# Expert layers of one group beside the norms of the next, in a graph layer with a mixture of experts on one core

## What was changed

The table `WHEN` is laid out anew. Seven products (`NORMS`) run at slots 4 to 18 beside the edges of the next group. The 24 expert products (`CHAIN`) run at slots 19 to 56, of which 40 and later are slots 0 and later of the group after that; the mixing products are at slots 21 to 24. A body of the loop therefore holds the edges of one group, products of the group before it, and the last expert products of the group before that. The norm products use banks 6 and 7, the experts banks 4 and 5, and the mixing products bank 0. Expert products wait for one bank at a time, and their matmuls go bank by bank. `x` gets a second tile for the sum, the steps of each engine are counted by two semaphores, some tiles are separated, and the row loads and stores move in the DMA queue.

```diff
+HALVES = 2 * BS
 CHAIN = [f"l{n + 1}_{t - n}" for t in range(NX + 2) for n in range(3) if 0 <= t - n < NX]
-WHEN = {"attnT": 4, "o": 6, "up_0": 9, "up_1": 10, "down": 13, "rowsT": 16, "route": 18, "l1_0": 18, "l1_1": 19, "mixT": 20,
-        "l2_0": 21, "l1_2": 22, "l2_1": 23, "l3_0": 24, "bo_0": 24}
-for _n, _x in enumerate(CHAIN[6:]):
-    WHEN[_x] = 25 + _n * 14 // 18
-    if _n == 1:
-        WHEN["bo_1"] = WHEN[_x]
-PRODUCTS = list(WHEN)
-EXPERTS = [x for x in PRODUCTS if x[0] == "l"]
+WHEN = {"attnT": 4, "o": 6, "up_0": 9, "up_1": 10, "down": 13, "rowsT": 16, "route": 18}
+NORMS = list(WHEN)
+WHEN.update({x: 19 + n * 38 // len(CHAIN) for n, x in enumerate(CHAIN)})
+WHEN.update({"mixT": 21, "bo_0": 23, "bo_1": 24})
+EXPERTS = sorted((x for x in WHEN if x not in NORMS), key=lambda x: WHEN[x])
+PRODUCTS = sorted(WHEN, key=lambda x: WHEN[x])
...
-for _x in EXPERTS:
+for _x in CHAIN:
     ACT_OF[_x] = [_x + "_0", _x + "_1"] if _x[:2] != "l3" else []
-    DVE_OF[_x] = {"l1": [], "l2": [_x + "_lo0", _x + "_lo1"], "l3": [_x + "_add"]}[_x[:2]]
+    DVE_OF[_x] = {"l1": [], "l2": [_x + "_lo0", _x + "_lo1"], "l3": [_x + "_add0", _x + "_add1"]}[_x[:2]]
     POOL_OF[_x] = [_x + "_lo0", _x + "_lo1"] if _x[:2] == "l1" else []
+
+
+class Both:
+
+
+
+    def __init__(self, sems, of):
+        self.norms = Steps(sems[0], [x for p in NORMS for x in of[p]])
+        self.experts = Steps(sems[1], [x for p in EXPERTS for x in of[p]])
+
+    def of(self, name):
+        return self.norms if name in self.norms.names else self.experts
+
+    def at(self, s, name):
+        return self.of(name).sem, self.of(name).at(s, name)
+
+    def sem(self, p):
+        return self.norms.sem if p in NORMS else self.experts.sem
...
+        xa = sb("x_tile", [GN, TG, D], F32)
+        xb = sb("x_sum", [GN, TG, D], F32)
         actT = sb("actT", [128, 2, KC, TT], F16)
-        gnT = sb("gnT", [128, 2, KC, TT], F16)
-        wide = sb("wide", [128, 4, TT], F32)
-
-        rows = wide[0:GN].rearrange("p a b -> p (a b)")[:, 0:TG * D].rearrange("p (g d) -> p g d", g=TG)
+        rowT = sb("rowT", [128, 2, KC, TT], F16)
+        wide_space = sb("wide", [128, TG * D], F32)
+        wide = wide_space[:, 0:KC * TT].rearrange("p (m t) -> p m t", m=KC)
+
+        rows = wide_space[0:GN].rearrange("p (g d) -> p g d", g=TG)
+        wideb = sb("wide_experts", [128, 4, TT], F32)
+        upper = sb("up_parts", [128, 2, 2, KC, TT], F16)
         parts = sb("parts", [128, 4, 2, KC, TT], F16)
         mT = sb("mix_parts", [128, 2, GN], F16)
         st = sb("st", [128, 2 * TG, 6], F32)
...
-        PE = Steps(sem("tensor_steps"), PRODUCTS)
-        AC = Steps(sem("scalar_steps"), [x for p in PRODUCTS for x in ACT_OF[p]])
-        DV = Steps(sem("vector_steps"), [x for p in PRODUCTS for x in DVE_OF[p]])
-        PO = Steps(sem("pool_steps"), [x for p in PRODUCTS for x in POOL_OF[p]])
+        two = lambda n: (sem(n + "_norm_steps"), sem(n + "_expert_steps"))
+        PE, AC, DV, PO = (Both(two(n), of) for n, of in (("tensor", {p: [p] for p in PRODUCTS}), ("scalar", ACT_OF),
+                                                         ("vector", DVE_OF), ("pool", POOL_OF)))
         pQ, pW = (ps[1], ps[2]), ps[3]
-        pair = [t["psum"][:, 4:6, :], t["psum"][:, 6:8, :], t["psum"][:, 0:1, :]]
-
-        PAIR = {"attnT": 0, "o": 1, "up_0": 0, "up_1": 1, "down": 0, "rowsT": 1, "route": 1, "mixT": 2, "bo_0": 2, "bo_1": 2}
-        for n, x in enumerate(CHAIN):
-            PAIR[x] = n % 2
+        norm_bank, expert_bank, mix_bank = t["psum"][:, 6:8, :], t["psum"][:, 4:6, :], t["psum"][:, 0, :]
+        bank_of = lambda p: norm_bank if p in NORMS else expert_bank if p in CHAIN else mix_bank
 
         TAKEN = {"attnT": (DV, "attnT_lo"), "o": (AC, "o_out"), "up_0": (AC, "up_0_1"), "up_1": (AC, "up_1_1"),
                  "down": (DV, "x1"), "rowsT": (DV, "rowsT_lo"), "route": (DV, "logit"), "mixT": (DV, "mixT_lo"),
-                 "bo_0": (DV, "bo_0_add"), "bo_1": (DV, "bo_1_add")}
-        for x in EXPERTS:
-            TAKEN[x] = (DV, x + "_add") if x[:2] == "l3" else (AC, x + "_1")
+                 "bo_0": (DV, "bo_0_add1"), "bo_1": (DV, "bo_1_add1")}
         LOW = {x: DV if x == "o" or x[:2] == "l2" else PO for x in PRODUCTS}
-        adds = ["x1"] + [p + "_add" for p in PRODUCTS if p[:2] in ("l3", "bo")]
+        adds = [p + "_add1" for p in EXPERTS if p[:2] in ("l3", "bo")]
         CW, CQ = RK, 2
 
 
         def wide_of(p):
-            n = 0 if p[:2] == "l1" or p == "up_0" else 2
-            return wide[:, n:n + 2, :]
+            if p[:2] == "up":
+                return wide[:]
+            return wideb[:, 2 * int(p[1]) - 2:2 * int(p[1]), :]
 
         def parts_of(p):
             if p[:2] == "up":
-                return parts[:, int(p[3])]
+                return upper[:, int(p[3])]
             return parts[:, 2 * (int(p[1]) - 1) + int(p[3:]) % 2]
 
-        def schedule(s, edges_step, product, late):
-
-            for b in range(BS):
-                for half in range(2):
-                    if edges_step:
-                        edges_step(b, half)
-                    if product:
-                        for p in PRODUCTS:
-                            if WHEN[p] + late == 2 * b + half:
-                                product(s, p)
-
         def stream(eng, edges_step, product, late):
+
+            def body(edges, now, old):
+
+                for slot in range(HALVES):
+                    if edges is not None:
+                        edges_step(edges, slot // 2, slot % 2)
+                    for p in PRODUCTS:
+                        if WHEN[p] + late == slot and now is not None:
+                            product(now, p)
+                        elif WHEN[p] + late == slot + HALVES and old is not None:
+                            product(old, p)
 
             if general:
                 with eng.Fori(0, NS) as i:
-                    schedule(i, None, product, late)
+                    for p in PRODUCTS:
+                        product(i, p)
                 return
-            schedule(None, lambda b, h: edges_step(0, b, h), None, late)
-            with eng.Fori(0, NS - 2) as i:
-                schedule(i, lambda b, h: edges_step(i + 1, b, h), product, late)
-            schedule(NS - 2, lambda b, h: edges_step(NS - 1, b, h), product, late)
+            body(0, None, None)
+            body(1, 0, None)
+            with eng.Fori(0, NS - 3) as i:
+                body(i + 2, i + 1, i)
+            body(NS - 1, NS - 2, NS - 3)
             for b in range(2):
                 for half in range(2):
                     edges_step(NS, b, half)
-            schedule(NS - 1, None, product, late)
+            body(None, NS - 1, NS - 2)
+            body(None, None, NS - 1)
...
+                        inc(v.tensor_scalar(mixd[:], mix, DESC, None, ALU.mult))
                     elif p[:2] == "bo":
                         h = int(p[3])
                         wait(PE, p)
-                        wait(DV, adds[adds.index(p + "_add") - 1])
-                        inc(v.scalar_tensor_tensor(xt[:, 2 * h:2 * h + 2, :].rearrange("p g d -> p (g d)"), bk[0:GN, 0, :], DESC,
-                                                   xt[:, 2 * h:2 * h + 2, :].rearrange("p g d -> p (g d)"), ALU.mult, ALU.add))
+                        v.wait_ge(stored, 16 * s + 16)
+                        wait(DV, "x1")
+                        inc(v.scalar_tensor_tensor(xb[:, 2 * h:2 * h + 2, :].rearrange("p g d -> p (g d)"), bk[0:GN, :], DESC,
+                                                   xa[:, 2 * h:2 * h + 2, :].rearrange("p g d -> p (g d)"), ALU.mult, ALU.add))
...
@@ -1737,13 +1793,15 @@
                         e = int(p[3:])
                         wait(PE, p)
                         wait(DV, "mix_d")
-                        wait(DV, adds[adds.index(p + "_add") - 1])
+                        wait(DV, adds[adds.index(p + "_add1") - 1])
                         for g in range(TG):
-                            i = v.scalar_tensor_tensor(xt[:, g, :], bk[0:GN, g // 2, (g % 2) * D:(g % 2 + 1) * D],
-                                                       mixd[:, g, e:e + 1], xt[:, g, :], ALU.mult, ALU.add)
-                        inc(i)
-
-                v.sem_inc(DV.sem, 1)
+                            i = v.scalar_tensor_tensor(xb[:, g, :], bk[0:GN, g // 2, (g % 2) * D:(g % 2 + 1) * D],
+                                                       mixd[:, g, e:e + 1], xb[:, g, :], ALU.mult, ALU.add)
+                            if g % 2:
+                                inc(i)
...
                 def product(s, p):
-                    q = PAIR[p]
-                    bk = pair[q]
-                    before = [x for x in PRODUCTS[:PRODUCTS.index(p)] if PAIR[x] == q]
-                    if before:
-                        eng, name = TAKEN[before[-1]]
-                        e.wait_ge(eng.sem, eng.at(s, name))
-                    else:
```

(162 more changed lines are left out.)

40 lines of the change are left out of this document (19 added, 21 removed).

## The program it belongs to

```python
N, E, D, H, R = 5000, 40000, 256, 8, 9       # B = 40 graphs of 125 nodes; 85000 edges with loops; 9 edge types
dh = D // H
h = _layernorm(x)
hn = graph_norm(h, gn1_w, gn1_b, gn1_ms)
# rel_graph_conv: W = einsum(comb, bases); segment_sum((hn @ W)[etype, src], dst) + bias; relu
Q = rel_graph_conv(hn, src, dst, etype, q_bases, q_comb, q_bias).reshape(N, H, dh)
K = rel_graph_conv(hn, src, dst, etype, k_bases, k_comb, k_bias).reshape(N, H, dh)
V = rel_graph_conv(hn, src, dst, etype, v_bases, v_comb, v_bias).reshape(N, H, dh)
score = exp(clip(sum(K[src] * Q[dst], axis=-1, keepdims=True) / sqrt(dh), -10.0, 10.0))
wV = segment_sum(score * V[src], dst, N)
z = segment_sum(score, dst, N)
attn = (wV / (z + 1e-06)).reshape(N, D)
h1 = attn @ O_w + O_b
h2 = graph_norm(h1, gn2_w, gn2_b, gn2_ms)
x = x + relu(h2 @ ffn1_w + ffn1_b) @ ffn2_w + ffn2_b
f = _layernorm(x)
w = softmax(f @ Wr + br)                      # 8 experts
for e in range(8):
    t = relu(bn(f @ W1[e] + b1[e]))
    t = relu(bn(t @ W2[e] + b2[e]))
    x = x + w[:, e:e+1] * (t @ Wo[e] + bo[e])
return x
```

## Baseline

| what | value |
|---|---|
| time, median of 3 runs (lowest to highest) | 3101.28 us (3101.14 to 3115.52) |
| profiled execution, its own time | 3102.97 us |
| its span in the profile | 3101.4 us |
| PE / PE weight load, share of the span | 78% / 57% |
| DVE / ACT / POOL, share of the span | 59% / 33% / 62% |
| mean granted TensorE clock | 0.889 of full speed |

### One profiled run, no edit

The page is one execution under the profiler, slowest core; times in us unless marked ns, Lnnn a source line. Parts: engine busy times, 40 slices in busy tenths (PEclk is TensorE's granted clock), DMA queues, the critical chain, the costliest instruction groups (busy, mean ns, idle before and its releaser), DMA issues.

```text
span 3101.4 us, 47269 instructions
## 1 busy us (share of the span) xinstructions
PE 2431.1 (78%) x15289; PEld 1757.3 (57%) x15289; DVE 1837.9 (59%) x3753; ACT 1018.2 (33%) x1946; POOL 1923.6 (62%) x1945
## 2 busy tenths in 40 slices
PE   3642389898999898963678787979797979797967
PEld 1110378777777777752456565656465656565644
DVE  1778423333333333326787878787878787878743
ACT  1322111111111111112145454545363636353535
POOL 1330477777777777735766676767676767677702
PEclk9665599999999999986789898989898989898989
DMA  5323344444444444436755555555546464655400
GB/s 128 100 72 123 100 120 120 120 120 119 119 119 120 124 119 119 120 118 208 227 152 161 154 160 160 154 164 148 171 140 183 128 182 135 180 144 178 136 15 8
DMA packets 177396, 416.40 MB, mean 134 GB/s; under 512 B 34148, under 2 KB 86492, under 8 KB 176862
## 3 DMA queue, kind: packets, MB, share of 16 engines
q0 software_dynamic: 105792, 315.51, 35.1%
q1 hardware_dynamic: 60556, 78.30, 8.1%
q10 hardware_dynamic: 10946, 21.49, 2.5%
HBM read 382.28 MB, written 34.11 MB: 134 GB/s over the span
## 4 chain that ended last, share of the span: by engine, by line
PE 33%; DVE 11%; issue 5%; ACT 2%; DMA 1%; POOL 1%; DVEq 0%; ACTq 0%; POOLq 0%
PE banks L1789 22%; PE banks L1773 9%; DVE kv_rows L1598 2%; PE banks L1761 2%; DVE score_raw L1631 2%; DMA kv_rows<-kv_table,kv_stage 1%; DVE prod L1624 1%; DVE x_tile L1742 1%; POOL kv_rows L1479 1%; DVE wide L1688 1%; ACT parts L1566 1%; ACT wide L1565 1%; DVE st L1660 0%; PE banks L1811 0%; DVE wide L1713 0%
## 5 line engine op out<-in xcount | busy, mean ns | idle before, releaser
L1479 POOL DMA_INDIRECT kv_rows<-kv_table,kv_stage x800 | 852.6, 1066 | 295.7 <-issue 211.7
L688 POOL DMA_INDIRECT rows<-hn_table,src_stage x800 | 760.0, 950 | 356.1 <-issue 240.3
L807 PE MATMUL banks<-w_parts,agg 128*125 128x384 f16 x4320 | 757.1, 333 | 0.0
L807 PEld LDWEIGHTS banks<-w_parts,agg 128*125 128x125 f16 x4320 | 587.3, 140 | 110.8
L1773 PE MATMUL banks<-kv_rows,hot_node 128*125 128x264 f32 x1600 | 443.9, 425 | 125.8 <-DVE kv_rows L1598 116.4
L745 DVE TENSOR_TENSOR agg<-banks,agg 128x450 f16<-128x450 f32 x200 | 125.3, 627 | 588.5 <-ACT agg L705 588.5
L1773 PEld LDWEIGHTS banks<-kv_rows,hot_node 128*125 128x125 f32 x1600 | 319.0, 207 | 210.2 <-issue 143.4
L1498 POOL TENSOR_TENSOR parts<-wide,parts 128x500 f16<-128x500 f32 x200 | 243.2, 1227 | 301.7 <-ACT parts L1566 301.0
L705 ACT ACTIVATE agg<-banks 128x450 f16<-128x450 f32 x200 | 111.9, 559 | 722.1 <-PE banks L793 718.0
L1565 ACT ACTIVATE wide<-banks,bn_bias,bn_scale 128x500 f32<-128x500 f32 x320 | 245.1, 766 | 231.7 <-PE banks L1789 227.3
L793 PE MATMUL banks<-hot,rows 128*128 128x108 f16 (+2 forms) x3200 | 216.7, 223 | 110.0 <-DMA rows<-hn_table,src_stage 99.3
(11 more groups left out here) (210 smaller groups left out, 2348.2 us busy)
## 6 DMA issues: line engine op xcount, KB each, us to landing
loc_rows<-node_in_window SPq DMA_DIRECT2D x40, 640.0 KB, 5.8
rows<-hn_table,src_stage POOLq DMA_INDIRECT x800, 3.7
kv_rows<-kv_table,kv_stage POOLq DMA_INDIRECT x800, 3.8
kv_table<-kvo SPq DMA_DIRECT2D x40, 250.0 KB
relation_weights<-res ACTq DMA_DIRECT2D x12, 576.0 KB
bases<-relation_weights ACTq DMA_DIRECT2D x9, 768.0 KB, 9.5
x_in<-in_x SPq DMA_DIRECT2D x20, 250.0 KB
hn_table<-hl SPq DMA_DIRECT2D x20, 250.0 KB
```

The costliest lines, as they stand in the source:

```text
L688: p.indirect_dma_start(out=rows[b % RING][:, k, :], out_offset=None, in_=t["tab"], in_offset=bass.IndirectOffsetOnAxis(ap=stage[q][:, col: ...
L807: m = e.matmul(cps[g % 2][h][0:GN, 0:HC], agg[g % 2][:, pa, kc, r, :], w[:, r, kc, pw, h * HC:(h + 1) * HC], start=(first == 0), stop=(fir ...
L1479: p.indirect_dma_start(out=kv[b % RK][:, k, :], out_offset=None, in_=t["kv"], in_offset=bass.IndirectOffsetOnAxis(ap=stage[h][:, col:col + ...
```

## Forecast, written ahead of the run

PE was taken to bound the overlapped groups at 89 to 90% busy. 3101 us less 90 (nine groups) and 6 (first group), plus 20 (longer end), gave 3025, taken as 3030 us, range 2985 to 3095.

## On the chip

The edit cost 1.6% of the run time.

The changed kernel takes 3149.36 us (3144.0 to 3166.15, 4 runs) against 3101.21 us (4 runs) before: ratio 1.0164, 95% interval 1.0142 to 1.0185, so 1.6% slower. The profiled execution has a span of 3142.3 us, 40.9 us more than before.

What follows compares the result with a forecast made beforehand.

Steps and rivals of the forecast that it cites:

- A group of 158 us has 25 us without PE work: Where edges and dense products overlap: PE's work is 133 us of a 158 us group, 17 idle us beside the norms.
- PE reaches 89 to 90% throughout: Overlapped stretch: a group takes 133 / 0.9 = 148 us, 10 us less, so nine groups save 90 us.
- expert half: The 77 us of a group before the change in which PE is busy 68.9 and DVE 61.7 us.
- The sum: Whole kernel: 3101 - 90 - 6 + 20 = 3025 us, taken as 3030.
- the prediction's 133 us of work: PE's busy time in one overlapped group before the change: 64.2 us beside the norms and 68.9 us in the rest.
- The first overlapped group saves 6 us more than the others: Start of the overlapped stretch: older experts are lacking there, which saves perhaps 6 us more.
- Eleven expert products left over from the group before lengthen the end by 8 us: After the last attn transpose: about 29 us of PE work falls into a stretch with 24 us idle, about 8 us longer.
- The single pair lengthens the end by 12 us: Last experts: ACT's two passes over two banks take 3.1 us, PE's product about 2.7 us; about 12 us longer.
- The rival: Overlapped stretch: PE waits for ACT behind edges' exp steps, group near 160 us, longer end, 3140 us; slower had chance 0.12.

## Review

### Why the prediction was wrong

The prediction was a gain, 3030 us with a range of 2985 to 3095; the kernel became slower. The main cause of the measured loss (3101 to 3149 us) is that all expert products now go through one pair of banks and are handed over whole: PE fills both banks (2.7 us), only then does ACT read the first (1.4 us), and only then may PE write again. In the end, which is the time after the last `attn` transpose, no edges run, and three products so take 12.5 us instead of 8.2. The end grew from 130.3 to 170.7 us, and that is nearly all of the loss. With two pairs put back for the last group alone, the time fell from 3149 to 3113 us, and the end from 170.7 to 136.4 us. With each bank reported as soon as PE had filled it, still in one pair, the kernel took 3056 us, 1.5% less than before the change.

Point by point:

- **A group of 158 us has 25 us without PE work, 17 of them beside the norms.** Read rightly, and there was something to gain: with the one pair and whole products in both, moving the expert products from packed to spread slots shortened a group from 177.8 to 158.2 us.
- **PE reaches 89 to 90% throughout, a group takes 148 us instead of 158, and nine groups save 90 us.** This step failed: nine groups took 1423.5 us against 1421.8. The share was taken from the expert half before, where products alternate between two pairs; the change takes one pair away. The sum charged that to the end and not to the overlapped stretch. There one pair, together with the rest of the new kernel, costs 19.8 us a group with the old slots (158.0 to 177.8), as much as spreading saves. With banks handed over one by one a group took 151.3 us, a PE share of 88% by the prediction's 133 us of work. The estimate was near only for that kernel, which wasn't the one it was made for.
- **The first overlapped group saves 6 us more than the others.** Right in kind, mis-sized: the first interval between transposes was 141.2 us, 19 us less than the mean of the eight later ones (160.2) and than the first one before the change (160.3). Ten expert products of an older group are absent from it. The later ones took 160.2 us each against 157.6 before and gave the gain back.
- **Eleven expert products left over from the group before lengthen the end by 8 us.** Right in size: with two pairs for the last group, the end was 6.1 us longer than before the change. The slot table leaves ten products there (slots 40 and later), not eleven.
- **The single pair lengthens the end by 12 us.** Mis-sized: with two pairs for the last group the end was 34.3 us shorter. The figures given (3.1 us of ACT against 2.7 us of PE) make at most 10 us over 24 products, so the 12 us don't follow from them either. ACT's 3.1 us a product were set beside PE's 2.7 us as if the two ran at the same time. That PE waits for one bank at a time says only when PE may write. PE's report, one semaphore step at a product's last matmul, is what ACT and DVE wait for, and it makes the two run one after the other: 4.3 us for each first or second layer.
- **The rival: the pair ties PE to ACT while edges run, a group stays near 160 us, 3140 us in all.** Its outcome came, at 158.2 us a group and 3149 us, and it had been given a small chance. It was argued by ACT's place behind the edges' exp steps. The runs show the whole-product handover as a larger part: with only that changed and ACT's order kept, a group fell to 151.3 us.

A rival found afterwards, that gathers issued late by POOL hold the group, has at most a smaller share. With POOL's 16 expert subtractions in each group left out, a group took 154.2 us. With them, and each bank reported, DVE still waited 59.3 us for gathers in eight groups (53.3 with the change), and yet a group took only 151.3 us. How the 6.3 us a group that remain with packed slots and handover by halves (164.3 against 158.0) divide between the single pair and other parts of the new kernel stays open.

### What to carry to other kernels

When a change gives up a buffer to allow an overlap, price the buffer at the stage where it is used most, and read on both sides of the handover: a producer that waits for half a buffer gains little if the consumer is told of it only when it is full. A measured busy share (89% here) belongs to the buffering that it was measured with, and can't be carried over to a kernel with less. Compare all rows of a wait list before and after, and not only the ones that are named alike: here the waits for edge work seemed to fall by 30 us and had for the most part changed their name. Two effects of 20 us a group that cancel look in the trace like a change that does nothing; running each alone shows both.

### What the runs showed of the hardware

DVE instructions became much longer while POOL ran a subtraction. In the changed kernel, around 2364 us (start, us, engine, line):

```profile
2360.30 2.23 POOL L1539 TENSOR_TENSOR up_parts<-wide,up_parts 128x500 f16<-128x500 f32 x2
2365.19 2.22 POOL L1539 TENSOR_TENSOR up_parts<-wide,up_parts 128x500 f16<-128x500 f32 x2
```

```profile
2359.68 3.99 DVE L1791 TENSOR_TENSOR parts<-wide_experts,parts 128x500 f16<-128x500 f32 x2 [3.99 <-ACT parts L1618]
2363.59 1.21 DVE L1684 TENSOR_REDUCE score_raw<-prod 128x32 f32<-128x1024 f32 x1
2364.72 2.82 DVE L1643 TENSOR_TENSOR hot_node<-iota,loc_cols 128x100 f32<-128x100 f16 x1
```

The one-hot comparison of L1643 takes 0.25 us elsewhere (median), and here 2.82, until 0.1 us after POOL's pair of subtractions ends. The weighing of `kv_rows` (1.21 us) has instructions of 3.9 us that meet the same kind of POOL work. They end 1.1 us after POOL's pair, about one weighing's own length. Its mean over the run rose from 1216 to 1322 ns: 21 us in 200 instructions. The rows are of the kernel before, of the changed kernel, and of the changed kernel without POOL's subtractions for the experts:

```profile
L1598 DVE TENSOR_TENSOR kv_rows<-kv_rows x200: 1208/1216/1257, 1431.1 to 2965.9; 128x1024 f32<-128x1024 f32 x100
L1651 DVE TENSOR_TENSOR kv_rows<-kv_rows x200: 1208/1214/3914, 1431.6 to 2960.5; 128x1024 f32<-128x1024 f32 x100
L1651 DVE TENSOR_TENSOR kv_rows<-kv_rows x200: 1206/1217/1227, 1437.3 to 2929.2; 128x1024 f32<-128x1024 f32 x100
```

All nine weighings of over 1.3 us in the changed kernel overlap a subtraction of POOL, and without the expert subtractions none is longer than 1.23 us. Not every meeting does it: 18 others overlap one and keep their length.

The Trainium skill, SBUF — State Buffer, section "SBUF: two separate sides", says that DVE and GpSimd share a pair of ports as an exclusive lock held for a whole instruction, also by a DVE instruction with two inputs in SBUF against a GpSimd one that reads SBUF. The trace agrees in that the long instructions finish only behind POOL's (0.1 us for the short one, 1.1 us for the weighing). It doesn't show who came first: the profile starts the 2.82 us comparison 0.47 us before POOL's subtraction.
